# Output projection of an attention stage as three fp32r products of split columns and weights

## What was changed

The weights `wo` are loaded into `wo_raw` and split in slots 12 to 15 of the first batch, ScalarE rounding them to `wo_hi` and VectorE subtracting to `wo_lo`. The columns of each quad go through one buffer `cx`; ScalarE rounds them into `cx_hi` and GpSimd subtracts into `cx_lo`. Each float32 product of the projection becomes three fp32r products into the same bank. The last two quads of a batch were normalised in slots 0 and 4 of the next batch, and are now in slots 0 and 3. `normalise` also waits until the `cx_lo` of the quad before is done. `x2o` and `xn2` take the place of `wo_raw`, `aff8` that of `sm`, and the wait for the gate weights moves to `logits`.

```diff
 
     with ExitStack() as st:
-        wo_sb = sb(st, "wo_sb", [P, DC, D])
+        wo_hi, wo_lo = sb(st, "wo_hi", [P, DC, D], F32R), sb(st, "wo_lo", [P, DC, D], F32R)
+        sb(st, "wo_line", [P, LINE + LINE // 2])
...
         least, sums = sb(st, "least", [QP, KSLOTS, QC]), sb(st, "sums", [QP, 2, QC, HG])
         parts, spread = sb(st, "parts", [QP, 2, QC * HG]), sb(st, "spread", [QP, 2, QC, P])
-        c_r, cx = sb(st, "c_r", [P, S]), sb(st, "cx", [P, NG, S])
+        c_r, cx = sb(st, "c_r", [P, S]), sb(st, "cx", [P, S])
         x2 = x_res
-        x2o, xn2 = sb(st, "x2o", [QP, QC, D]), sb(st, "xn2", [QP, QC, D])
+        wo_raw = sb(st, "wo_raw", [P, 2 * QC, D])
+        x2o, xn2 = wo_raw[0:QP, 0:QC], wo_raw[0:QP, QC:2 * QC]
         flags_sb = sb(st, "flags_sb", [QP, 2, 4, QC])
         lg, ex = sb(st, "lg", [QP, QC, E]), sb(st, "ex", [QP, QC, E])
         aff = sb(st, "aff", [QP, QC, B, E])
         lmax, lsum = sb(st, "lmax", [QP, QC]), sb(st, "lsum", [QP, QC])
-        aff8 = [sb(st, f"aff8_{j}", [BE, S]) for j in range(2)]
+        aff8 = [sm[0:BE, j, 0, 0:S] for j in range(2)]
         top_v, top_i = sb(st, "top_v", [BE, TOPK]), sb(st, "top_i", [BE, TOPK], U32)
 
         m_ps = [ps(st, f"m_ps{j}", [P, 2, 512]) for j in range(QC)]
...
                         if t == 10 and first:
-                            sp.dma_start(wo_sb[:], wo).then_inc(att_in, 16)
+                            sp.dma_start(wo_raw[:], wo).then_inc(att_in, 16)
...
 
+                def low_cx(b, q):
+
+                    hold(cxhi_done, NG * b + q + 1)
+                    nc.gpsimd.tensor_tensor(cx_lo[:, q, :, 0:QP], cx[:].rearrange("p (c n) -> p c n", c=QC), cx_hi[:, q, :, 0:QP],
+                                            ALU.subtract).then_inc(cxlo_done, 1)
+
                 def store_out(b):
                     hold(x2o_done, QC * b + QC)
...
                                 sines(b + 1, t // 2 - 1)
+                        if t % HG == 0:
+                            if t >= 2 * HG:
+                                low_cx(b, t // HG - 2)
+                            elif t == 0 and not first:
+                                low_cx(b - 1, NG - 2)
+                        if t == 3 and not first:
+                            low_cx(b - 1, NG - 1)
+                        if not last:
...
+                    low_cx(B - 1, NG - 2)
+                    low_cx(B - 1, NG - 1)
                     root(B - 1, 1, 2 * B)
...
                     nc.scalar.activation(c_r[:], o_ps[:, S:PAIR], ACT.Copy).then_inc(r_copied, 1)
+
+                def high_cx(b, q):
+
+                    act.wait_ge(cx_done, NG * b + q + 1)
+                    if q == 0:
+                        after(act, rest_made, R_USES * (b - 1) + R_Y + QC)
+                    nc.scalar.activation(cx_hi[:, q, :, 0:QP], cx[:].rearrange("p (c n) -> p c n", c=QC), ACT.Copy).then_inc(cxhi_done, 1)
+
+                def high_wo(k):
+                    act.wait_ge(att_in, 32)
+                    nc.scalar.activation(wo_hi[:, k], wo_raw[:, k], ACT.Copy).then_inc(wohi_done, 1)
 
                 def logit_exp(b):
                     act.wait_ge(lsub_done, b + 1)
...
                         if t % HG == 0:
+                            if t >= 2 * HG:
+                                high_cx(b, t // HG - 2)
+                            elif t == 0 and not first:
+                                high_cx(b - 1, NG - 2)
                             if t >= HG:
                                 copy_parts(b, t // HG - 1)
                             elif not first:
                                 copy_parts(b - 1, NG - 1)
+                        if t == 3 and not first:
+                            high_cx(b - 1, NG - 1)
+                        if first and t >= H - DC:
+                            high_wo(t - (H - DC))
...
                 def end():
+                    high_cx(B - 1, NG - 2)
                     copy_parts(B - 1, NG - 1)
                     for u in range(LEAD):
                         act.wait_ge(first.w_in[u], 16)
                         nc.scalar.activation(first.w_hi[u][:], first.w_raw[u][:], ACT.Copy).then_inc(first.whi_done, 1)
+                    high_cx(B - 1, NG - 1)
                     x2_columns(B - 1, 0)
...
                     dve.wait_ge(r_copied, NG * b + q + 1)
-                    if q == 0:
-                        after(dve, rest_made, R_USES * (b - 1) + R_Y + QC)
-                    nc.vector.tensor_tensor(cx[:, q], o_ps[:, 0:S], c_r[:], ALU.mult).then_inc(cx_done, 1)
+                    after(dve, cxlo_done, NG * b + q)
+                    nc.vector.tensor_tensor(cx[:], o_ps[:, 0:S], c_r[:], ALU.mult).then_inc(cx_done, 1)
+
+                def low_wo(k):
+                    dve.wait_ge(wohi_done, k + 1)
+                    nc.vector.tensor_tensor(wo_lo[:, k], wo_raw[:, k], wo_hi[:, k], ALU.subtract).then_inc(wolo_done, 1)
 
                 def turn_q(b, n):
...
                                 normalise(b, t // HG - 2)
-                            elif not first:
-                                normalise(b - 1, t // HG + 2)
+                            elif t == 0 and not first:
+                                normalise(b - 1, NG - 2)
+                        if t == 3 and not first:
+                            normalise(b - 1, NG - 1)
                         if first and t == FREE_TILES:
                             early_stores()
                         for pc in range(KC // 2):
...
                             mask_queries(b + 1)
+                        if first and t >= H - DC:
+                            low_wo(t - (H - DC))
                         for qc in range(QC):
...
 
+                def out_products(o, q, qc):
+
+                    nc.tensor.matmul(o, cx_hi[:, q, qc, 0:QP], wo_hi[:, q, :], start=(q == 0), stop=False)
+                    nc.tensor.matmul(o, cx_hi[:, q, qc, 0:QP], wo_lo[:, q, :], start=False, stop=False)
+                    return nc.tensor.matmul(o, cx_lo[:, q, qc, 0:QP], wo_hi[:, q, :], start=False, stop=(q == NG - 1))
+
                 def project_out(b, qc, k, last):
 
                     if k == 0:
                         if qc == 0:
-                            pe.wait_ge(att_in, 32)
+                            pe.wait_ge(wolo_done, DC)
                             pe.wait_ge(ahead_free, F_USES * (B if last else b + 3))
-                            pe.wait_ge(cx_done, NG * (b + 1))
+                            pe.wait_ge(cxlo_done, NG * (b + 1))
                         pe.wait_ge(rest_free, R_USES * b + R_Y + qc + 1)
                     for q in range(NG // 2 * k, NG // 2 * k + NG // 2):
-                        mm = nc.tensor.matmul(w_ps[0:QP, :], cx[:, q, qc * QP:qc * QP + QP], wo_sb[:, q, :],
-                                              start=(q == 0), stop=(q == NG - 1))
+                        mm = out_products(w_ps[0:QP, :], q, qc)
                     if k == 1:
                         mm.then_inc(rest_made, 1)
 
...
                         pe.wait_ge(masked[qc], H * B)
-                        pe.wait_ge(att_in, 32)
-                    pe.wait_ge(cx_done, NG * b + quads[-1] + 1)
+                        pe.wait_ge(wolo_done, DC)
+                    pe.wait_ge(cxlo_done, NG * b + quads[-1] + 1)
                     for q in quads:
-                        mm = nc.tensor.matmul(m_ps[qc][0:QP, 0, :], cx[:, q, qc * QP:qc * QP + QP], wo_sb[:, q, :],
-                                              start=(q == 0), stop=(q == NG - 1))
+                        mm = out_products(m_ps[qc][0:QP, 0, :], q, qc)
                     if quads[-1] == NG - 1:
                         mm.then_inc(rest_made, 1)
 
@@ -1300,6 +1352,7 @@
                     turn(xn2, n, rest_made)
 
                 def logits(b):
+                    pe.wait_ge(att_in, 32)
```

More of the change, by code:

```diff
@@ L640, in attend @@
     with ExitStack() as st:
-        wo_sb = sb(st, "wo_sb", [P, DC, D])
+        wo_hi, wo_lo = sb(st, "wo_hi", [P, DC, D], F32R), sb(st, "wo_lo", [P, DC, D], F32R)
+        sb(st, "wo_line", [P, LINE + LINE // 2])
+        cx_hi, cx_lo = sb(st, "cx_hi", [P, NG, QC, P], F32R), sb(st, "cx_lo", [P, NG, QC, P], F32R)
         gw_sb = sb(st, "gw_sb", [P, DC, E])
@@ L683, in attend @@
         pv_done, cx_done = sem("pv_done"), sem("cx_done")
+        cxhi_done, cxlo_done, wohi_done, wolo_done = sem("cxhi_done"), sem("cxlo_done"), sem("wohi_done"), sem("wolo_done")
         lsub_done, lexp_done, aff_done = sem("lsub_done"), sem("lexp_done"), sem("aff_done")
```

## The program it belongs to

```python
def _L0_xattn_ref(query, key, value, mask, W_q, W_k, W_v, W_o):
    ...
    attn = jax.nn.softmax(scores, axis=-1)
    ctx = jnp.einsum('bhqk,bhkd->bhqd', attn, V)
    ctx = ctx.transpose(0, 2, 1, 3).reshape(b, -1, D_MODEL)
    return jnp.einsum('bsd,ed->bse', ctx, W_o)
...
x = x + jnp.tanh(g_xattn[0]) * _L0_xattn_ref(_layernorm(x, axis=-1), ctx_1024, ctx_1024, mask, W_q, W_k, W_v, W_o)
x = x + jnp.tanh(g_ffn[0]) * _L0_ffn_ref(_layernorm(x, axis=-1), gate_w, w_gate, w_up, w_down)
```

## Where the time went without the edit

| | before |
| --- | --- |
| time, median of 3 runs | 1766.08 us (1764.86 to 1767.35) |
| profiled execution | 1765.05 us, span 1763.2 us |
| TensorE busy | 1700.8 us (96%) |
| VectorE busy | 1038.4 us (59%) |
| ScalarE busy | 836.4 us (47%) |
| GpSimd busy | 227.3 us (13%) |
| float32 projection passes, batches 0 to 6 (L1266) | 112, 592 ns each |
| float32 projection passes, last batch (L1279) | 16, 602 ns each |

### One profiled run, no edit

How to read it: one execution, slowest core, us unless ns; L and a number is a source line. 1 busy time by engine, 2 the same in 40 slices (tenths; PEclk the granted TensorE clock), 3 DMA queues, 4 the chain that set the end, 5 groups by cost and what they waited for, 6 DMA issues and landing times.

```text
span 1763.2 us, 28609 instructions
## 1 busy us (share of the span) xinstructions
PE 1700.8 (96%) x10502; PEld 1515.6 (86%) x10502; DVE 1038.4 (59%) x1779; ACT 836.4 (47%) x1490; POOL 227.3 (13%) x306
## 2 busy tenths in 40 slices
PE   7999999999999999949999999999999999999996
PEld 7999998778877887628999999999999999999995
DVE  6766667888899889744535435445354354453541
ACT  3323225877888788714424334344244343443431
POOL 0000001232233123120002002020020020100101
PEclk9999999999999999969999999999999999999998
DMA  7644546756666666224335335343353353443421
GB/s 257 229 187 194 204 148 219 201 156 178 188 178 167 177 177 184 70 90 140 110 106 150 108 106 150 107 127 129 107 139 105 107 149 111 116 136 108 127 96 21
DMA packets 76797, 253.85 MB, mean 144 GB/s; under 512 B 11136, under 2 KB 11136, under 8 KB 75424
## 3 DMA queue, kind: packets, MB, share of 16 engines
q1 hardware_dynamic: 64704, 218.48, 38.7%
q0 software_dynamic: 12000, 34.14, 8.2%
HBM read 189.14 MB, written 52.43 MB: 137 GB/s over the span
## 4 chain that ended last, share of the span: by engine, by line
PE 54%; POOL 0%; issue 0%; DMA 0%; DVE 0%; DVEq 0%; ACT 0%; POOLq 0%
PE gu_ps L1674 12%; PE gu_ps L1673 12%; PE gu_ps L1672 12%; PE y_ps L1689 6%; PE y_ps L1691 6%; PE y_ps L1690 6%; PE y_ps L1699 1%; PE gu_ps L1658 1%; POOL out L1532 0%; DMA xg<-xn_rows,both_i 0%; POOL xg L1523 0%; PE gu_ps L1727 0%; DVE y_sb L1609 0%; DVEq L1481 0%; DVE xs_lo L1604 0%
## 5 line engine op out<-in xcount | busy, mean ns | idle before, releaser
L1672 PE MATMUL gu_ps<-xs_hi,ws_hi 128*128 128x448 f32 x1024 | 371.1, 362 | 1.4 <-DVE xs_lo L1604 1.4
L1674 PE MATMUL gu_ps<-xs_hi,ws_lo 128*128 128x448 f32 x1024 | 372.2, 363 | 0.0
L1673 PE MATMUL gu_ps<-xs_lo,ws_hi 128*128 128x448 f32 x1024 | 372.0, 363 | 0.0
L1599 DVE TENSOR_TENSOR ws_lo<-w_raw,ws_hi 128x1024 fp32r<-128x1024 f32 x189 | 231.7, 1226 | 182.9 <-ACT ws_hi L1551 182.6
L1551 ACT ACTIVATE ws_hi<-w_raw 128x1024 fp32r<-128x1024 f32 x189 | 198.6, 1051 | 151.3 <-PE y_ps L1691 151.3
L912 ACT ACTIVATE sm<-sm,least 112x752 f32<-112x752 f32 x256 | 233.9, 922 | 4.9 <-DVE least L1026 4.8
L1026 DVE CUSTOM_DVE_ANT_0 sm<-m_ps,mq 112x752 f32<-112x752 f32 x256 | 229.3, 933 | 3.2 <-PE m_ps L1326 1.9
L1342 PE MATMUL t_ps<-cst,sm 112*128 112x112 f32 x1536 | 216.6, 264 | 3.4 <-ACT e_t L919 1.7
L1342 PEld LDWEIGHTS t_ps<-cst,sm 112*128 112x128 f32 x1536 | 176.3, 142 | 43.0 <-issue 27.7
L1672 PEld LDWEIGHTS gu_ps<-xs_hi,ws_hi 128*128 128x128 f32 x1024 | 192.4, 188 | 15.0 <-issue 1.7
L1673 PEld LDWEIGHTS gu_ps<-xs_lo,ws_hi 128*128 128x128 f32 x1024 | 192.9, 188 | 14.2
(11 more groups left out here) (161 smaller groups left out, 2427.3 us busy)
## 6 DMA issues: line engine op xcount, KB each, us to landing
w_raw<-wstream SPq DMA_DIRECT2D x192, 512.0 KB, 3.5
ks<-k_split SPq DMA_DIRECT2D x192, 192.0 KB, 3.3
k_split<-k_split SPq DMA_DIRECT2D x32, 768.0 KB, 3.3
v_rows<-v_out SPq DMA_DIRECT2D x16, 768.0 KB, 4.9
vs<-v_rows SPq DMA_DIRECT2D x16, 768.0 KB, 6.8
c_raw<-ctxT SPq DMA_DIRECT2D x7, 1504.0 KB, 10.5
qs<-q_hi POOLq DMA_DIRECT2D x64, 112.0 KB, 3.2
mq_raw<-maskq SPq DMA_DIRECT2D x7, 656.2 KB, 6.8
```

The costliest lines, as they stand in the source:

```text
L1599: nc.vector.tensor_tensor(w_lo[s][:], w_raw[s][:], w_hi[s][:], ALU.subtract).then_inc(wlo_done[s], 1)
L1672: nc.tensor.matmul(o, w_hi[s][:, w], xs_hi[:, c], start=(c == 0), stop=False)
L1673: nc.tensor.matmul(o, w_hi[s][:, w], xs_lo[:, c], start=False, stop=False)
L1674: mm = nc.tensor.matmul(o, w_lo[s][:, w], xs_hi[:, c], start=False, stop=(c == DC - 1))
```

## On the chip

New time over old: 1.006, so slower.

| | before | changed |
| --- | --- | --- |
| median, 5 runs each | 1765.38 us (1762.5 to 1767.35) | 1775.04 us (1773.85 to 1776.86) |
| profiled execution, span | 1765.05 us, 1763.2 us | 1776.62 us, 1774.8 us |
| VectorE, ScalarE, GpSimd busy | 1038.4, 836.4, 227.3 us | 1046.0, 849.2, 250.1 us |

The ratio is 1.006 (95% interval 1.0049 to 1.007): the kernel became 0.6% slower, 9.7 us.

A forecast was written before the change was run, and what follows sets the result against it. TensorE was taken to bound the attention stage (59.81 of 60 us busy), VectorE close behind at 53. 1766.1 - 6.3 (products) + 1 (weight split) + 0.5 (tail) gave about 1761.3 us; predicted 1761 us, range 1755 to 1766.5.

The forecast's parts named there:

- the weight split in the first batch: First batch: splitting puts some 0.6 us on ScalarE and on VectorE in each of four slots; 1 us counted.
- worst case: Case for a slower kernel: no gain in slots 4 to 7, weight splits 2.5 us, tail 2 us: 1770 us; slower 0.07.
- The products' gain: Output projection, slots 5 to 7: three fp32r products save 1.4 us a batch; 0.9 us taken, 6.3 us over seven batches.
- the 0.5 us: Projection slots 5 to 7: part of the 1.4 us a batch not reaching the end, as TensorE waits for packed VectorE.
- Rounding and subtraction fit in idle time in steady state: Attention's steady state: ScalarE's rounding, 0.36 us a quad, and GpSimd's subtraction, about half of 1.14 us, fit in idle time.
- The tail: End of attention: rounding, subtraction and handovers add about 1.2 us, shorter products save about 1.2 us; loses about 0.5 us.
- The way to the other side: VectorE's masks already set the pace of slots 4 to 7, so no gain there; splits 2.5 us, tail 2 us: 1770 us.

## Afterwards

### Why the prediction was wrong

The change was forecast at 1761 us, faster, in a range of 1755 to 1766.5 us; it came out at 1775.04 us against 1765.38 us.

- **Main cause: the weight split in the first batch.** It was put down at 1 us, as four small instructions on two engines. It cost 9.74 us: slots 12 to 15 of the first batch took 21.39 us instead of 11.65 us. About 8 us of that was a wait with what followed from it, and 1.7 us the work. VectorE subtracts each quarter ahead of the masks of its slot, while ScalarE rounds that quarter at the end of the same slot, and ScalarE runs behind VectorE. So VectorE waited 7.7 us for it, TensorE waited for VectorE's masks, and its granted clock fell (0.84 on average over the stretch). With VectorE's half taken one slot later and behind the masks, with all work kept, the four slots took 13.32 us at full clock and the kernel 1769.2 us, 4.8 us above the kernel before where the change was 9.7 us above it. With the wait put back into a kernel in which GpSimd's subtractions had been moved as well, the four slots took 21.40 us again, and the kernel went from 0.8 us below the kernel before to 4.1 us above it. By these times the wait is worth 4.8 us, less than the some 8 us of the traces; where the rest goes is not shown. The forecast priced the durations and not the order; even its worst case gave the split only its 2.5 us of work.

- **The products' gain: held.** 0.9 us a batch was forecast to come through. Slots 4 to 7 went from 18.56 to 17.67 us. Two errors cancelled in it: 1.4 us a batch was forecast as saved and 0.5 us as lost to VectorE, and it was 1.13 and 0.24 us. TensorE's timeline shows 12 products of a block from 553.86 to 556.70 us, 2.84 us for 3.43 us before, and a half block from 558.48 to 559.93 us, 1.45 us for 1.72 us: 0.59 plus twice 0.27, 1.13 us a batch. The first product of each run starts the second only 0.30 us later, instead of 0.23 us. With one float32 product in place of the three, in the kernel with the weights subtracted later and GpSimd's subtractions moved, the slots took 18.52 us instead of 17.65 us and the kernel 5.4 us more, taken from the kernel before on each chip. The reading behind the 0.5 us was weak: the scores that began at 606.88 us stood behind transposes that TensorE had begun at 606.57 us, and not only behind the mask that ended at 606.43 us.

- **"Rounding and subtraction fit in idle time in steady state": wrong.** This took the whole of the gain. A batch of 58.10 us stayed at 58.08 us. The forecast read windows of 60 us, in which VectorE is busy for 53 us and ScalarE for 49 to 50 us. By four slots, VectorE and ScalarE were busy for 11.5 to 11.9 of 12 us in slots 8 to 15, and had 2.2 to 5.4 us idle in each of the other two stretches. Both additions of the first two quads fall into these slots. GpSimd's subtraction met VectorE's TENSOR_SCALAR instructions and made them slower, the mask from 0.94 to 1.40 us. With the same subtractions moved away from them, the batch took 57.43 us, and without any it took 57.39 us: the meeting cost 0.67 us a batch. With the move alone the kernel's time fell by 5.6 us, from 1769.2 to 1763.62 us, so by the medians this step weighs as much as the wait; by the traces the wait is the larger. Another 0.23 us stayed in slots 12 to 15, where ScalarE was busy for 12.10 of 12.23 us. That this is the rounding is not shown: with the rounding left out a batch took 57.42 us, but that kernel also subtracted earlier, and its mask stayed slow.

- **The tail: held.** It was forecast to lose about 0.5 us, with 1.2 us more from the last columns to the projection. It lost 0.65 us, with 1.22 us more at that place (1.67 instead of 0.45 us).

- **The way to the other side** named the wrong place, VectorE's masks in slots 4 to 7. Those slots gained; what could not take more work were slots 8 to 15.

The sum by the profiled executions, whose spans differ by 11.6 us: 1.36 us are lost ahead of slot 12 of the first batch (0.95 us of it ahead of slot 4; the cause is open), 9.74 us in the split, 1.19 us in the six batches that follow; 1.34 us are gained in the last batch, and 0.65 us are lost in the tail. In the 1.19 us stands one stretch, slots 12 to 15 of the third batch, with 14.14 us instead of 12.00 us: the granted clock is 0.57 from 472 to 476 us. In the kernel before, those slots run at full clock; why it fell here is not shown.

### What to carry to other kernels

An instruction that waits for another engine costs that engine's lag, not its own duration: before work is put at the head of an engine's slot, ask how far behind the engine that feeds it stands, and put it one slot later where the data isn't needed at once. Read idle time by the stretch into which new work falls: an engine at 53 of 60 us may have next to none for eight slots in a row (0.2 to 0.5 us of 12). New work on GpSimd is free only where VectorE isn't at an instruction that it slows.

### What the runs showed of the hardware

- **GpSimd and VectorE.** Behind a GpSimd TENSOR_TENSOR that began 0.06 us earlier and took 0.67 us, VectorE's TENSOR_SCALAR of 1500 elements took 1.41 us; with no subtraction in the kernel it took 0.94 us. The Trainium skill says in "SBUF — State Buffer", section "Who interferes with whom", that a VectorE instruction in a mode with two ports contends with GpSimd, that a `tensor_scalar` can be one, and that the one that issues second is fully blocked until the first ends. The trace agrees that VectorE is held, for 0.47 us, where 0.61 us of the subtraction were left when the mask began. It doesn't agree that the second always is. In the kernel before the same mask began 0.87 us after a GpSimd TENSOR_SCALAR, stood wholly within it and took 0.94 us. That GpSimd instruction took 2.26 us; of the same pair in the changed kernel, the one that this mask did not overlap took 1.57 us. So there the GpSimd instruction was the one held, though it had begun first. In the kernel with the subtractions moved it went the other way in two batches with the same timing: the mask began 0.87 us after such a TENSOR_SCALAR and took 1.47 us, and the GpSimd instruction took 1.55 us. What decides it is open.

```profile
510.79 2.26 POOL L827 TENSOR_SCALAR x2o<-x_res,flags_sb 112x512 f32<-112x512 f32 x1
```
```profile
511.66 0.94 DVE L1018 TENSOR_SCALAR mq<-mq_raw 112x1500 f32<-112x1500 int32 x1
```
```profile
466.80 1.57 POOL L831 TENSOR_SCALAR wo_raw<-x_res,flags_sb 112x512 f32<-112x512 f32 x1
```
```profile
568.24 1.55 POOL L831 TENSOR_SCALAR wo_raw<-x_res,flags_sb 112x512 f32<-112x512 f32 x1
```
```profile
569.11 1.47 DVE L1062 TENSOR_SCALAR mq<-mq_raw 112x1500 f32<-112x1500 int32 x1
```

- **TensorE's clock.** The clock fell in a stretch with short waits, in a stage that had run at full clock: after an idle of 2.61 us the granted clock was 0.55 from 343.05 to 346.10 us, and 32 passes took 3.05 instead of 1.72 us. With the weights subtracted a slot later, TensorE idled 1.57 us in all in the 13.32 us of these slots, and they ran at full clock. The Trainium skill's "TensorE: Matmul & The Clock Gate", section "What's actually happening", names two levels, 1.2 and 2.4 GHz, of which the lower is the idle one; both durations fit that.
